# Expert outputs scattered to token order tile by tile, instead of stored in order and gathered

### What is the reference?

```python
x = x + tanh(g_xattn[0]) * L0_attention(layernorm(x), ctx)
x = x + tanh(g_ffn[0])   * L0_ffn(layernorm(x))     # top 2 of 8 experts, and a shared one
x = x + tanh(g_xattn[1]) * L1_attention(layernorm(x), ctx)
x = x + tanh(g_ffn[1])   * L1_ffn(layernorm(x))     # top 4 of 32 experts, and a shared one

def L1_ffn(x):                                      # weights of the k experts: tw
    tw, ti = top_k(softmax(x @ gate_w.T), 4);  tw = tw / sum(tw)
    y  = sum over the chosen e of  tw_e * ((silu(rg @ Ug_e.T @ Cg_e.T) * (ru @ Uu_e.T @ Cu_e.T)) @ Rd.T @ Ud_e.T @ Cd_e.T)
    return y + shared(x)                            # rg = x @ Rg.T, ru = x @ Ru.T
```

### What does the change do?

Each row tile's output is scattered by an indirect DMA of GpSimd, as soon as it is copied out, to the place of its (choice, token) pair in a DRAM array with one plane per choice; rows of a tile that hold no pair go to spare rows behind the planes. The destinations come from one more set of small matmuls (`rows_places`) and nine VectorE steps in layer 1, seven in layer 0 (`destinations`). SyncE then reads each token tile's K rows back with one plain DMA. GpSimd alternates gathers and scatters in the row tiles. In layer 1 the outputs have a buffer for each of the 8 token tiles, and the order of the stages within an iteration is another on PE, ACT and DVE. In layer 0 all mixing is done by VectorE ahead of the second attention.

```diff
-MIX_DVE = 6
...
-LN_CUTS = ((3, T), (T - 1, T), (1, 2, 4, T), (T - 1, T))
+LN_CUTS = ((3, T), (T - 1, T), (4, T), (T - 1, T))
...
-    sorted_y = nc.dram_tensor("sorted_y", (NT * P, C), F32, kind="Internal").ap()
+    y_planes = [nc.dram_tensor(f"y_planes{n}", (k * TOKENS + nt * P, C), F32, kind="Internal").ap()
+                for n, k, nt in ((0, K0, NT0), (1, K1, NT))]
...
-        got = sb("got", [P, NGOT, K1 * C], side="right")
+        got = sb("got", [P, T, K1 * C], side="right")
...
-            def rows_out(n0, nt, src):
-
-                with sp.Fori(0, nt // NOUT) as i:
+            def free_slots(n0, nt):
+
+                with sp.Fori(n0 // NOUT, (n0 + nt) // NOUT) as i:
                     for q in range(NOUT):
-                        k = i * NOUT + q
-                        sp.wait_ge(RW["tYe"], n0 + k + 2)
-                        sp.dma_start(sorted_y[bass.ds(k * P, P), :], src[:, q, :]).then_inc(st_y[q], 16)
-
+                        sp.wait_ge(st_y[q], i * 16 + 16)
+                        sp.sem_inc(free_y[q], 16)
+
+            def fetch_outputs(number, t, k, dst, sem_):
+
+                src = y_planes[number][0:k * TOKENS, :].rearrange("(k t p) c -> t p k c", k=k, p=P)
+                sp.dma_start(dst.rearrange("p (k c) -> p k c", k=k), src[t]).then_inc(sem_, 16)
...
-            rows_out(0, NT0, r0_y)
-            sp.dma_start(V1[:], a["vbd0"]).then_inc(ld_v[2], 16)
+                sp.sem_inc(free_y[n], 16)
+            free_slots(0, NT0)
+            for t in range(T):
+                if t == NGOT:
+                    sp.dma_start(V1[:], a["vbd0"]).then_inc(ld_v[2], 16)
+                if t >= NGOT:
+                    sp.wait_ge(F["mix"], K0 * (t - NGOT + 1))
+                fetch_outputs(0, t, K0, got0[:, t % NGOT, :], ld_got[t % NGOT])
...
-            rows_out(NT0, NT, ysb)
+            free_slots(NT0, NT)
+            for t in range(T):
+                fetch_outputs(1, t, K1, got[:, t, :], ld_got1[t])
...
-                        if layer == 1 and isinstance(t, int) and t == 0:
-                            fetch0(5)
-                            roots(2, (2,))
-                        elif layer == 1 and isinstance(t, int) and t == 1:
-                            fetch0(6)
-                            fetch0(7)
-                            pool.wait_ge(F["mix"], MIX_DVE * K0)
-                            pool.wait_ge(F["res"], T)
-                            for u in range(MIX_DVE, T):
-                                mix0(u)
-                        elif layer == 1 and isinstance(t, int) and t == 2:
-                            roots(2, (3,))
...
-            def fetch_rows(L, n0, dst):
+            def exchange_rows(L, n0, dst, src):
 
                 tile_tokens(L)
                 pool.wait_ge(tabled, 16 * (L.number + 1))
                 pool.wait_ge(RT["tokens"], L.number + 1)
 
-                for n in range(L.NT):
+                def gather(n):
                     if n >= NIN:
                         pool.wait_ge(RW["tX"], n0 + n - NIN + 1)
                     g.indirect_dma_start(dst[:, n % NIN, :], None, row_table[:, :],
                                          bass.IndirectOffsetOnAxis(ap=L.token_of[:, n:n + 1], axis=0)
                                          ).then_inc(ld_in[n % NIN], 16)
 
-                for n in range(NOUT):
-                    pool.wait_ge(st_y[n], 16 * ((n0 + L.NT) // NOUT + 1))
-
-            def fetch_outputs(L, t, dst):
-
-                for k in range(L.K):
-                    g.indirect_dma_start(dst[:, t % NGOT, k * C:(k + 1) * C], None, sorted_y[0:L.NT * P, :],
-                                         bass.IndirectOffsetOnAxis(ap=L.slot[:, k * T + t:k * T + t + 1], axis=0)
-                                         ).then_inc(ld_got[t % NGOT], 16)
-
-            def mix0(t):
-
-                pool.wait_ge(ld_got[t % NGOT], 16 * K0 * (t // NGOT + 1))
-                got = got0[:, t % NGOT, :].rearrange("p (k c) -> p k c", k=K0)
-                g.tensor_tensor(got, got, L0.tw[:, t, 0:K0].unsqueeze(2).to_broadcast([P, K0, C]), ALU.mult
-                                ).then_inc(F["weighted"], 1)
-                pool.wait_ge(F["weighted"], t - MIX_DVE + 1)
-                for k in range(K0):
-                    g.tensor_tensor(X[:, col(t, C)], X[:, col(t, C)], got[:, k, :], ALU.add).then_inc(F["mix"], 1)
-                    pool.wait_ge(F["mix"], t * K0 + k + 1)
-
-            def fetch0(t):
-                if t >= NGOT:
-                    pool.wait_ge(F["mix"], K0 * (t - NGOT + 1))
-                fetch_outputs(L0, t, got0)
-
-            fetch_rows(L0, 0, r0_in)
-            for t in range(3):
-                fetch0(t)
-            roots(2, (0,))
-            fetch0(3)
-            roots(2, (1,))
-            fetch0(4)
+                for n in range(2 * NIN):
+                    gather(n)
+                pool.wait_ge(RT["dest"], L.number + 1)
+                for n in range(L.NT):
+                    pool.wait_ge(RW["tYe"], n0 + n + 2)
+                    g.indirect_dma_start(y_planes[L.number][:, :], bass.IndirectOffsetOnAxis(ap=L.dest[:, n:n + 1], axis=0),
+                                         src[:, n % NOUT, :], None).then_inc(st_y[n % NOUT], 16)
+                    if n + 2 * NIN < L.NT:
+                        gather(n + 2 * NIN)
+
+            exchange_rows(L0, 0, r0_in, r0_y)
+            roots(2)
...
-            fetch_rows(L1, NT0, rin)
-            for t in range(T):
-                if t >= NGOT:
-                    pool.wait_ge(G["mix"], K1 * (t - NGOT + 1))
-                fetch_outputs(L1, t, got)
+            exchange_rows(L1, NT0, rin, ysb)
...
-                row_tile_order(act, step, NT, (("X", 4), ("G", 3), ("D", 1), ("R", 1)),
+                row_tile_order(act, step, NT, (("D", 1), ("G", 3), ("X", 4), ("R", 1)),
...
+            def destinations(L):
+
+                dve.wait_ge(RT["place_mm"], L.number + 1)
+                pl = L.places
+                c.step(v.tensor_copy(pl[:, 0:L.K, :], place_bank[L.number][:, 0:L.K * L.NT].rearrange("p (k n) -> p k n", k=L.K)))
+                for k in range(1, L.K):
+                    c.step(v.scalar_tensor_tensor(pl[:, 0, :], pl[:, k, :], float(k + 1), pl[:, 0, :], ALU.mult, ALU.add))
+                c.step(v.tensor_scalar(pl[:, L.K, :], iota_row[:, 0:L.NT], float(P), float((L.K + 1) * TOKENS), ALU.mult, ALU.add))
+                c.step(v.tensor_scalar(pl[:, L.K, :], pl[:, L.K, :], consts[:, CO_TOK:CO_TOK + 1], None, ALU.add))
+                c.step(v.scalar_tensor_tensor(pl[:, L.K, :], pl[:, 0, :], 0.0, pl[:, L.K, :], ALU.is_equal, ALU.mult))
+                c.step(v.scalar_tensor_tensor(pl[:, L.K + 1, :], pl[:, 0, :], float(TOKENS),
+                                              T2h[1][:, L.tokens:L.tokens + L.NT], ALU.mult, ALU.add))
+                v.scalar_tensor_tensor(L.dest[:], pl[:, L.K + 1, :], -float(TOKENS), pl[:, L.K, :], ALU.add, ALU.add
+                                       ).then_inc(RT["dest"], 1)
...
-                dve.wait_ge(st_y[q], (all_n // NOUT + 1) * 16 if isinstance(n, int) else (all_n - q) * (16 // NOUT) + 16)
+                dve.wait_ge(free_y[q], (all_n // NOUT + 1) * 16 if isinstance(n, int) else (all_n - q) * (16 // NOUT) + 16)
...
-                        if layer == 1 and isinstance(t, int):
-
-                            for u in {0: (2,), 1: (3,), 2: (4, 5)}.get(t, ()):
-                                mix0(u)
-                            if t == 1:
-                                norm_factors(2, 2)
-                            elif t == 3:
-                                dve.wait_ge(F["mix"], T * K0)
-                                for u in range(MIX_DVE, T):
-                                    norm_stats(u)
-                                norm_factors(2, 3)
...
+                destinations(L0)
...
-                        mix0(0)
-                        norm_factors(2, 0)
                     low(t)
                     if t > T - TAIL0:
                         residual(t - 1)
-                mix0(1)
+                        for u in range(2):
+                            mix0(2 * (t - T + TAIL0 - 1) + u)
+                norm_factors(2, 0)
+                residual(T - 1)
+                for t in range(2 * TAIL0 - 2, T):
+                    mix0(t)
                 norm_factors(2, 1)
-                residual(T - 1)
...
+                destinations(L1)
...
-                row_tile_order(dve, step, NT, (("W", 4), ("H", 2), ("G", 3), ("Y", 0)),
+                row_tile_order(dve, step, NT, (("W", 4), ("G", 3), ("Y", 0), ("H", 2)),
...
-                    dve.wait_ge(ld_got[t % NGOT], 16 * (K1 * (t // NGOT + 1) + K0 * T // NGOT))
+                    dve.wait_ge(ld_got1[t], 16)
...
-                    ins = mm(bank[:, L.tokens:L.experts], L.row_hot[:, j, :], L.tile_hot[:, j, :],
```

(43 more changed lines are left out.)

### What does the profiler show before the change?

One profiled execution on the slowest core, in us unless ns is written; L12 is line 12 of the kernel. 1 busy time (PEld: TensorE's weight loads), 2 busy tenths in 40 slices (PEclk: granted clock), 3 DMA queues, 4 the chain that ended last, 5 costly groups with the idle time before them and its releaser, 6 DMA issues.

```text
span 507.7 us, 10494 instructions
## 1 busy us (share of the span) xinstructions
PE 424.0 (84%) x3350; PEld 313.2 (62%) x3351; DVE 293.0 (58%) x762; ACT 208.4 (41%) x509; POOL 198.5 (39%) x200
## 2 busy tenths in 40 slices
PE   0768785688899998859988999599999999998872
PEld 0336653378799988547776877356666666657661
DVE  4678996366566645766763129435555555543664
ACT  1327653221344422274553665244444444542220
POOL 2277824004534205892202000753333333205773
PEclk9999987567999999988999999769999999999997
DMA  8702341100244426248002889233333333312443
GB/s 291 252 0 65 120 130 51 54 31 12 80 118 117 100 69 243 74 141 331 3 1 57 300 291 321 88 89 107 103 103 100 106 103 102 91 63 83 133 126 93
DMA packets 29314, 60.17 MB, mean 119 GB/s; under 512 B 5430, under 2 KB 18958, under 8 KB 28902
## 3 DMA queue, kind: packets, MB, share of 16 engines
q1 hardware_dynamic: 23526, 44.06, 25.5%
q0 software_dynamic: 5760, 15.74, 11.5%
HBM read 47.20 MB, written 12.58 MB: 118 GB/s over the span
## 4 chain that ended last, share of the span: by engine, by line
PE 66%; DVE 13%; POOL 7%; issue 5%; ACT 4%; DMA 3%; SPq 0%; POOLq 0%; DVEq 0%; ACTq 0%
PE S L1624 7%; PE b L1580 7%; PE b L1635 6%; POOL got L592 6%; PE b L1643 6%; PE T L1630 3%; PE b L1374 3%; PE T L1360 2%; PE b L1617 2%; PE S L1427 2%; PE b L1427 2%; PE S L1351 2%; PE S L1428 2%; PE S L1429 2%; PE b L1429 2%
## 5 line engine op out<-in xcount | busy, mean ns | idle before, releaser
L582 POOL DMA_INDIRECT rin<-row_table,token_of x48 | 46.1, 959 | 69.3 <-PE b L1617 64.6
L592 POOL DMA_INDIRECT got<-sorted_y,slot x48 | 46.9, 978 | 53.7 <-DMA sorted_y<-ysb 21.3
L1229 DVE COPY hT<-T 88x256 f32<-88x256 f32 x48 | 20.2, 421 | 48.5 <-PE T L1630 48.5
L1624 PE MATMUL S<-wG,rT 128*64 128x176 f32 x192 | 40.8, 337 | 0.0
L1624 PE MATMUL S<-Wf,rT 128*64 x192 | 40.8, 337 | 0.0
L1580 PE MATMUL b<-rawx 128*128 128x176 f32 (+1 forms) x192 | 39.9, 345 | 0.6 <-ACT Asf L754 0.6
L1635 PEld LDWEIGHTS b<-hT,rdw 88*128 88x128 f32 x192 | 25.1, 190 | 18.1 <-DVE hT L1229 17.7
L1580 PEld LDWEIGHTS b<-rawx 128*128 128x128 f32 x192 | 29.6, 190 | 7.4 <-ACT Wf L760 3.8
L1635 PE MATMUL b<-hT,rdw 88*128 88x128 f32 x192 | 34.1, 300 | 0.0
L582 POOL DMA_INDIRECT r_in<-row_table,token_of x24 | 22.9, 952 | 28.1 <-PE b L1525 25.0
L374 POOL TENSOR_TENSOR Kbd<-kT,consts_sb 128x1024 f32<-128x1024 f32 x14 | 26.5, 1892 | 15.5 <-PE S L1351 15.4
(11 more groups left out here) (276 smaller groups left out, 1157.6 us busy)
## 6 DMA issues: line engine op xcount, KB each, us to landing
rawx<-in_wexp SPq DMA_DIRECT2D x32, 496.0 KB, 5.0
sorted_y<-ysb SPq DMA_DIRECT2D x48, 128.0 KB, 1.7
raw<-in_w SPq DMA_DIRECT2D x8, 745.0 KB, 4.1
sorted_y<-r_y SPq DMA_DIRECT2D x24, 128.0 KB, 1.7
V<-in_vbd SPq DMA_DIRECT2D x2, 1088.0 KB, 12.7
V<-in_vbd SPq DMA_DIRECT2D x1, 2176.0 KB, 8.5
X<-in_x SPq DMA_DIRECT2D x1, 1024.0 KB, 7.7
row_table<-xn_all SPq DMA_DIRECT2D x1, 1024.0 KB, 5.6
```

The lines of the kernel that those rows point to most:

```text
L582: g.indirect_dma_start(dst[:, n % NIN, :], None, row_table[:, :], bass.IndirectOffsetOnAxis(ap=L.token_of[:, n:n + 1], axis=0)).then_inc(l ...
L592: g.indirect_dma_start(dst[:, t % NGOT, k * C:(k + 1) * C], None, sorted_y[0:L.NT * P, :], bass.IndirectOffsetOnAxis(ap=L.slot[:, k * T + ...
L1229: v.tensor_copy(hT[:, b, :], T2h[b][0:FB, 0:2 * P]).then_inc(RW["tHe"], 1)
L1624: ins = mm(S2h[b][r * GR:(r + 1) * GR, h * I1:(h + 1) * I1], rT[:, b, h * P + r * GR:h * P + (r + 1) * GR], w, start=True, stop=True)
```

### How fast was the old version?

| what | before |
|---|---|
| PE busy | 424.0 us, 84% |
| DVE, ACT, POOL busy | 293.0, 208.4, 198.5 us |
| row tiles of layer 0 in the chain | from about 131.8 to 187.5 us |
| first work of the second attention on PE (key projection, L1406) | starts at 204.17 us, 3.67 us long, then L1415 for 1.90 us |
| the same matmul (L1525) in the chain, every fourth row tile of layer 0 | 147.10, 156.10 and 165.10 us, so 2.25 us a tile |
| row tiles of layer 1 | first transpose at 330.02 us, last output copy at 457.87 us |
| start of stage H of two successive row tiles (L1630, timeline) | 446.72 and 449.26 us, 2.54 us apart |
| gathers of layer 1 outputs (L592) | first at 460.97 us, last at 500.40 us |
| first and last mixing of layer 1 (L1256) | start at 467.82 and 503.39 us |

### Did it help?

The kernel now needs 0.79% more time.

The changed kernel took 514.4 us (median of 20 runs, 509.7 to 518.84), the kernel before 511.33 us (20 runs, 506.57 to 520.46). The ratio is 1.0079, with a 95% interval of 1.0043 to 1.0116: slower by 0.8%, so within 2% of it. The profiled run took 514.06 us, its span is 512.2 us. Single runs of one kernel spread over 9 to 14 us; the ratios leave out the runs that lie more than 1.5% above the fastest of their kernel.

What follows compares the result with a forecast made beforehand. The prediction took GpSimd's queue of indirect gathers to set the time at layer 1's end, and TensorE to be busy throughout its row tiles. Sum: 509.5 - 7.5 - 4 + 3 + 3 - 2 = 502 us, between 493 and 512.

Steps and rivals of the forecast that it cites:

- The end of layer 1: End of layer 1: with GpSimd's queue of indirect gathers gone, the kernel ends about 7.5 us earlier.
- The stage order: Layer 1's row tiles: G beside Y and X beside H gain 0.08 us a tile, 4 us in all.
- GpSimd, said to hold: Row tiles: two indirect DMAs take GpSimd 2.5 us a tile, just under the period; eight tiles ahead, it should just hold.
- Layer 0's row tiles: Layer 0's row tiles: they run at 2.25 us, under GpSimd's 2.5, but the lead of eight tiles absorbs that.
- The destinations: Layer 0, before the row tiles: the destinations stand in VectorE's way, +3 us.
- the added matmuls: Ahead of the row tiles: the added matmuls hide under the 3.92 us that TensorE waits for the first gather.
- The mixing ahead of the second attention: Before layer 0's last residual: mixing four token tiles delays the second attention some 3 us; the other four fit beside key projection.
- the 2 us that an attention without mixing was to give back: Second attention: with no mixing in it, it gives back about 2 us.
- The forecast of the other side: Both row loops: a 1.6 us scatter makes GpSimd bound them at 2.85 us, kernel about 520 us; slower by over 2%: 0.12.

### Why was the prediction wrong?

The prediction said 502 us, between 493 and 512, and the kernel took 514.4, 0.8% more than before. What made it slower: the 7.1 us won at the end were outweighed by 2.0 us lost in layer 0's row tiles and 9.6 us between them and layer 1's feed-forward part, 6.9 of these because TensorE ran the second attention's key and value projections at 1.2 GHz instead of 2.4 (14.2 us instead of 7.3). What kept it from being faster all the same: a scatter beside each gather makes GpSimd the bound of layer 1's row tiles, and takes back nearly all that the new order of the stages gives there. With four matmuls whose result nobody reads, in TensorE's gap ahead of that projection, the changed kernel took 503.55 us, and with layer 1's outputs stored plainly instead of scattered 504.38 us. No run had both.

**The end of layer 1, forecast 7.5 us shorter: right.** The shared expert, the mixing and the output took 42.7 us instead of 49.8. VectorE no longer waits 0.8 us a token tile, and 2.5 us in the last, for gathered outputs. Its mixing follows its sum at once, and its period is 4.3 us instead of 5.1. The first mixing starts 9.9 us after the last output copy in both kernels, as forecast. The plain reads of 512 KB land in 7.4 us by the page, but several are in flight together, and the trace shows no wait of VectorE for one in layer 1.

**The stage order, forecast 0.08 us a tile and 4 us in all: the mechanism was right, the size three times too small, and the gain did not come through.** Alone in the kernel before, the order took a row tile from 2.54 to 2.27 us and the stage from 127.9 to 118.3 us. The chain shows how. In the old order H takes 0.35 us, Y 0.58, R 0.64; in the new one 0.22, 0.43, 0.45, while X goes from 0.22 to 0.37 and G from 0.75 to 0.80. G and Y work in 64-wide pieces and X, H and R do not: X, H, Y and R are each dearer behind a stage of the other kind, and the new order has two such changes a tile instead of four. The Trainium skill, "TensorEngine Tiling (Array Packing)", Key Properties, says that changing the tiling mode drains TensorE; the traces agree in so far as X, H, Y and R cost 0.13 to 0.19 us more right behind a change than without one; G stands behind a change in both orders. That the change of width is the cause is read from these durations; no run changed the width alone.

**GpSimd, said to hold with 2.5 us a tile "just under the period" and a lead of eight tiles: this step failed.** It compared GpSimd with the old period, and put two indirect DMAs at 2.50 us. A scatter took 0.99 us and a gather 0.97, with 0.30 between two, 2.57 us a tile against the 2.27 that the new order leaves to TensorE; over 48 tiles no lead of eight covers 0.3 us each. The changed kernel's chain of waits, where the lead is used up, goes through GpSimd:

```profile
393.35 0.97 POOL rin L584
394.32 0.30 issue
394.62 1.06 POOL y_planes L593
395.68 0.30 issue
395.99 2.78 DMA rin<-row_table,token_of
```

With layer 1's scatters replaced by plain stores the row tiles took 117.0 us, with them 127.2. With the old order beside the scatters they took 128.2. So beside the new order the scatters cost 10.2 us in this stage, beside the old one next to nothing (128.2 against 127.9), and the changed kernel keeps 0.7 of the order's 9.6.

**Layer 0's row tiles, said to absorb the same load by the lead: wrong by 2.0 us.** TensorE's period is 2.25 us there. The chain of the changed kernel turns to GpSimd near the end of the stage, and one transpose waits for its rows:

```profile
177.88 0.99 POOL y_planes L593
178.87 0.31 issue
179.17 4.05 DMA r_in<-row_table,token_of
183.27 0.44 PE b L1518 x2
```

The stage takes 59.1 us instead of 57.1. That gather landed 4.05 us after its issue; in the kernel before the gathers of this stage took 2.8 us (median).

**The destinations, forecast at 3 us in front of layer 0's row tiles: mis-sized.** The first row tile starts 0.3 us later, and the first gather of its rows at 124.0 us instead of 124.1: only the scatters wait for the destinations. In layer 1 the router with its nine steps and the added matmuls, said to hide, takes 59.7 us instead of 59.3.

**The mixing ahead of the second attention, forecast at +3 and -2 us: this step failed, and by the most.** The delay was about what was said: TensorE's last two waits in front of the key projection grew from 1.34 and 0.92 us to 2.27 and 2.43, by 2.4 us together. That the projection starts only 1.0 us later (16.5 us after the last output copy instead of 15.5) is luck: from 188 to 192 us the kernel before, with TensorE busy throughout, had a granted clock of 0.57, and the changed one had 1.00. In the kernel with layer 1's outputs stored plainly, which has the changed layer 0 and such a fall, it starts 17.8 us after that copy. The prediction priced the gap in TensorE's work by its length and took the speed behind it for given. Behind the longer waits, with TensorE busy for 1.57 us of each 4, the granted clock fell from 1.00 to 0.50 and stayed there until 228 us. TensorE's timeline of the kernel before:

```profile
201.94 0.36 PE L1427 MATMUL b<-whi,hhi 128*128 128x256 f32 x1 [1.34 <-DVE X L1116]
...
204.17 3.67 PE L1406 MATMUL b<-ctxT,wkv_sb 64*128 64x512 f32 x8 [0.92 <-DVE X L1116]
```

Of the changed kernel:

```profile
203.75 0.35 PE L1419 MATMUL b<-whi,hhi 128*128 128x256 f32 x1 [2.27 <-DVE X L1097]
...
207.50 7.16 PE L1398 MATMUL b<-ctxT,wkv_sb 64*128 64x512 f32 x8 [2.43 <-DVE X L1097]
```

The two projections took 6.9 us more, the attention behind them 1.7 more (61.0 us instead of 59.3), and the 2 us that an attention without mixing was to give back did not appear. Filling the gap with the unread matmuls brought the clock back to 1.00, this part of the kernel from 91.6 to 81.8 us and the whole to 503.55 us, with the same loads beside it (375 against 372 GB/s); moving the mixing behind the last residual brought 508.86 us, as TensorE then waited 2.50 us for the first normed tile and the clock fell there. The Trainium skill, "TensorE: Matmul & The Clock Gate", Part 1, describes the full clock as something that activity has to keep up, with half the rate as the default; the traces agree, with 0.50 behind the two waits and 1.00 where they were filled.

How much of the loss belongs to the change has a limit. The kernel before can have the same fall: its layer 0 ran the projections at full clock in its own profile, and at half clock when only layer 1's stage order was changed. With the changed layer 0, no unread matmuls and the mixing where the change put it, all three profiles (the changed kernel, with plain stores, with the old order) show half clock. Two unread matmuls gave the kernel before 3.1 us (0.994 of its time), and four gave the changed kernel 9.8 (from 1.0079 to 0.9887 of the time of the kernel before), so the widened gap accounts for some 6 to 7 us, an estimate from these ratios that agrees with the 6.9 us of the traces. With the matmuls in both, the change would be worth 2 to 3 us (503.55 against 505.81 us, or 0.9887 against 0.994). These come from different sets of runs, and the 0.9887 has an interval of 0.9791 to 0.9983, so not even the sign of this difference is shown.

**The forecast of the other side,** a scatter of 1.6 us that bounds both row loops at 2.85 us, named the right engine for layer 1. The scatter cost 0.99 us, about as much as a gather; the count of two was enough.

### What carries over to other kernels?

When a change speeds up one engine's loop and also loads another engine, compare the added load with the new period, not with the old one: GpSimd's 2.57 us cost next to nothing beside 2.54 and spoiled 2.27. Before work on another engine is moved to where TensorE waits for it, look at what TensorE does right after the wait; here waits of 2.27 and 2.43 us were followed by half the clock for the next 14 us of matmuls, and a few unread matmuls in the gap show in one run whether that is so. Try putting stages that use TensorE in pieces of the same width next to each other: here the new order was worth 9.6 us of its stage by itself.

### What did the runs show that was not expected?

- The clock fall at a given place does not follow from the code there alone: the same layer 0 code projected its keys in 3.67 us in one profile and started them at half clock in another (a 512-wide piece 1.06 us instead of 0.59).
- Where 64-wide pieces and full-width matmuls change over, four of the five stages took 0.13 to 0.19 us more, and TensorE is shown as busy all the same: 25.0 of 25 us in the old order, 24.8 in the new.
- A scatter holds GpSimd for 0.99 us and a gather for 0.97, and a pause of 0.30 us stands between two indirect DMAs even when nothing is waited for: 1.29 us for each, nearly a quarter of it pause.
